# Moving routing work behind the probabilities' copy in steps 2 to 4, place marks behind the maxima in step 7, and the first tokens' turn in step 8

## The chip, the cores and the metric

One core of one Trainium2 chip runs the whole program. The metric is device time in microseconds (us) of one execution; the median of three executions stands for the kernel. A change of this kernel can be told from none from about 1% on, which is 13.5 us.

## What is computed

Two transformer layers on a tensor of 4 sequences x 512 tokens x 256. Cut to what matters here, layer 0 is:

```python
xn = layernorm(x)
attn    = softmax(causal(rope(xn Wq) @ rope(xn Wk).T / sqrt(128))) @ (xn Wv) @ Wo   # 16 heads of 128
scores  = softmax(xn @ gate_w.T)                    # 64 experts
w, idx  = top_k(scores, 6)
# every expert gets up to 64 of its tokens, in token order:
eo      = (silu(gx @ Wgate[e]) * (gx @ Wup[e])) @ Wdown[e]
x = x + attn + sum_k w_k * eo[slot(token, k)] + shared_ffn(xn)
```

Layer 1 (polynomial attention with 16 heads of 16, a ternary feed-forward network, a 4-bit rounding) is not touched by the change.

## The kernel before, in words

Layer 0 is written out by hand as 64 steps, numbered g = 8 i + j. Iteration i is a pair of heads, j runs over four sequences and the two heads of the pair. Every engine has its own program (`attend`, once for each engine) and runs it strictly in order; the engines meet only at semaphores. The step is a software pipeline: in step g TensorE (PE) computes the scores of head g-1 (L1597, L1598), the query and key projections of head g (`mm3`, L1354 to L1356), a first filling (`fill`, n = 0: half of the values, or half of the output projection L1583), the transposes of the probabilities of head g-2 (L1634), a second filling (n = 1), and the attention product of head g-2 (L1654). Beside it

- VectorE (DVE) takes the row maxima of the scores (L1059), multiplies and adds the rotary terms (L1069, L1078, L1089), and copies one third of the transposed probabilities out of PSUM (L1103, tile `pT`); the other two thirds are ScalarE's (L727).
- ScalarE (ACT) takes the exponentials once it has the maxima (L702), then copies the swapped halves of queries and keys (L717, L718), the values (L664) and `pT`.
- GpSimd (POOL) does the crossed rotary product (L524), divides the probabilities (L531), and issues the indirect DMAs that gather tokens for the experts (L501).

In iteration 0 (steps 0 to 7) the routing of the experts runs in between. `inner_chores` (L940) stand inside a step, `chores` (L938) behind one: the gates' softmax (`expert_probs`, step 2), the best six (`best_experts`, behind step 2), one-hot hits of six choices (`name_experts`, step 3, L883 and L885), their sum `mask` (`mark_experts`, behind step 3, L889 and L891), the places of tokens in their experts' lists, which PE counts from `mask` (`count_places`, step 4 in two halves, L1386 and L1387) and DVE reads (`read_places`, `places`, L857), and the slots (`slots`, L926). Behind step 6, `find_places` makes the position of every choice and `mark_places(0)` the one-hot places of the first three choices (L910, tile `place`); `mark_places(1)` follows in step 7, at `point(0, 7, 0)`. PE turns hits and places into a list of tokens for every slot in two halves (`sum_tokens`, L1401), and `slot_tokens`, behind step 7, makes the indices `ids` of it (L929 to L935).

From `ids` on, two queues start: SP loads the shared and the first experts' weights (L435, L436, L416, L417), and POOL gathers the first 128 tokens (tile `gx`). In step 8, the first with experts, PE turns them (`turn_tokens`, L1519), DVE copies the result out (tile `gxT`, L1082), PE multiplies with the gate and up weights (`gate_up`, L1530), ACT and DVE apply silu, and PE multiplies with the down weights behind the attention product (`down`, L1536). Steps 8 to 39 each serve two experts in this way.

PE's program waits at the first instruction that isn't ready, and all behind it waits too. The lines that matter are these: PE's attention product needs `pT` of both copying engines, the scores of the next step overwrite the banks that `pT` is copied from, the maxima of the next step stand on DVE behind all routing work of this one, and ACT's exponentials behind these maxima.

Of the kernel before, what the change touches and what calls it, by code (L numbers as in the profile page):

```python
# [16 lines left out]
B, S, D = 4, 512, 256  # L17
# [31 lines left out]
PER = B * 2  # L49
# [114 lines left out]
def build(nc, a, out):  # L164

    ctx = ExitStack()
    with ctx:
# [650 lines left out]
        def _(dve):  # L818
# [94 lines left out]
            def find_places():  # L913

                slots(4)
                dve.wait_ge(slot_read, TOPK)
                chain.then(v.scalar_tensor_tensor(cpos[:], idxf[:, :, 0:TOPK].rearrange("p t k -> p k t"), -float(CAP), slotf[:], ALU.mult, ALU.add))
                chain.then(v.tensor_scalar(cposb[:], cpos[:], float(SLOTS), None, ALU.add))
                v.tensor_scalar(hit, hit, row1[:, 0:1], None, ALU.mult).then_inc(hit_rows, 1)
                mark_places(0)  # L920

# [20 lines left out]
            def point(i, j, n):  # L942
                if (i, j, n) == (0, PER - 1, 0):
                    mark_places(1)
                if (i, j, n) == (PAIRS - 1, PER - 1, 3):
                    normalise(0)
                if (i, j, n) == (PAIRS, 0, 6):
                    low_rows(0)
                if (i, j, n) == (PAIRS, 1, 6):
                    dve.wait_ge(table_ld, TABLES)  # L950
                    dve.wait_ge(combined, GATHERS)
                    rotate(0, 0)
                if (i, j, n) == (PAIRS, 1, 4):
                    rotate(0, 1)
                if (i, j, n) == (PAIRS, 2, 5):
                    rotate(0, 2)
                    rotate(0, 3)
                if (i, j, n) == (PAIRS, 3, 4):
                    head_means(0)
# [23 lines left out]
            def add_outputs(g, j, n, combine):  # L983
# [4 lines left out]
                if combine:  # L988
                    need(dve, combined, gathered_half(g - 1) if n else gathered(g - 1))
                v.tensor_tensor(rows, rows, bank(2), ALU.add).then_inc(out_add, 1)  # L990

            def combine_rows(g, first, end, outputs):
# [56 lines left out]
            def attend(i, j, project=True, experts=False, shared=False):  # L1049
# [25 lines left out]
                if project:  # L1075
# [3 lines left out]
                    point(i, j, 2)  # L1079
                    if experts:  # L1080
                        dve.wait_ge(gxT_ps, g - PER * EXPERTS_AT + 1)
                        v.tensor_copy(gxT[:].rearrange("p k c -> p (k c)"), bank(6, 0, D)).then_inc(gxT_rdy, 1)  # L1082
                if j % 2 and (inner or g >= 5):
                    add_outputs(g, j, 0, combine)
                if project:
# [8 lines left out]
                    point(i, j, 3)  # L1094
                if isinstance(i, int) and (i, j) in inner_chores:
                    inner_chores[i, j]()
                point(i, j, 6)
                if combine:
                    combine_rows(g - 1, gathered(g - 1), gathered_half(g - 1), g - 4)
                if inner or 2 <= g <= STEPS + 1:  # L1100
                    dve.wait_ge(pT_ps, 3 * (g - 2) + 2)
                    need(dve, ctx_ps, g - 2)
                    v.tensor_copy(pT[:, 512:1024], ps[:, 4 * 512:5 * 512]).then_inc(pT_dve, 1)  # L1103
                point(i, j, 4)
                if experts:
# [243 lines left out]
        def _(pe):  # L1349
# [140 lines left out]
            def point(i, j, n):  # L1490
                if isinstance(i, int) and i == 0 and j == PER - 1 and n in (1, 4):
                    sum_tokens(n // 4)
                if (i, j, n) == (PAIRS, 0, 0):
# [92 lines left out]
            def attend(i, j, project=True, experts=False, shared=False):  # L1586
# [17 lines left out]
                if project:  # L1604
# [10 lines left out]
                    point(i, j, 1)  # L1615
                    if experts:
                        turn_tokens(q, u, PER // 2 * (i - EXPERTS_AT) + j // 2 + 1)
# [6 lines left out]
                if inner or 2 <= g <= STEPS + 1:  # L1624
# [3 lines left out]
                    for blocks in ((0,), (1, 3), (2,)):  # L1628
# [6 lines left out]
                        last.then_inc(pT_ps, 1)  # L1635
                    point(i, j, 3)
                if experts:
                    gate_up(q, u, PER // 2 * (i - EXPERTS_AT) + j // 2 + 1)
# [168 lines left out]
```

## Time and profile before

| what | us |
|---|---|
| three executions, median (lowest, highest) | 1347.14 (1341.13, 1354.38) |
| profiled execution, its own time | 1346.18 |
| its span, from first to last instruction | 1344.4 |
| PE busy in the span | 1191.1 (89%) |
| DVE, POOL, ACT busy | 876.5, 687.5, 669.1 |
| mean granted TensorE clock | 0.946 of full speed |

The profiled execution lies 1 us below the median, and 1.8 us of its time lie outside the span. Busy shares are means over all stages; the change touches only the stretch from about 70 to 190 us, steps 2 to 8, so that stretch is read by itself. A row of the timeline gives the start in us, the duration in us, engine, line, operation, tiles and count; in brackets stand the idle time of the engine ahead of it and who ended it. A row that merges several instructions gives their whole duration. A row of windows gives the stretch and its length, then busy us and instructions of PE, PE's weight loads, DVE, ACT and POOL, the granted clock of PE as a share of 2.4 GHz, the busy share of the DMA engines, and GB/s.

### The profile page before, as it was taken

The numbers are of one execution on the slowest core, as the hardware profiler recorded it, in microseconds if no ns is written. First come the engines' busy times: TensorE is split into PE (matmuls) and PEld (weight loads), VectorE is DVE, ScalarE is ACT, GpSimd is POOL, SyncE is SP. The second block draws the span as 40 slices with busy tenths as digits, with TensorE's granted clock in tenths as the row PEclk, the third lists the DMA queues.
The fourth block names the chain that finished last, engine by engine and source line by source line (L and its number), as shares of the span: only waits on it lengthen the run. The fifth ranks groups of instructions, "written<-read, shape, count | busy, mean of one in ns | idle before, by whom it ended". The sixth has DMA issues, their size and how long they took to land. (4 is left out here: it accounts for less than half of the span.)

```text
span 1344.4 us, 20687 instructions
## 1 busy us (share of the span) xinstructions
PE 1191.1 (89%) x7312; PEld 882.6 (66%) x7312; DVE 876.5 (65%) x1504; ACT 669.1 (50%) x1407; POOL 687.5 (51%) x704
## 2 busy tenths in 40 slices
PE   3959789999999999999999999899985888788785
PEld 2737667777777777777877777666763555555452
DVE  5386755565665665656888876667765656757364
ACT  2325444555445445455444446565525557384642
POOL 1246444554545555545766567667843426253425
PEclk9789889999999999999999999999997889899796
DMA  6000022211212221130131113223300000000001
GB/s 223 1 0 1 1 87 85 74 52 60 100 53 76 83 73 56 45 115 13 40 133 40 40 30 74 35 33 63 53 12 0 1 1 1 1 1 1 1 1 63
DMA packets 27848, 61.33 MB, mean 46 GB/s; under 512 B 5729, under 2 KB 12386, under 8 KB 27490
## 3 DMA queue, kind: packets, MB, share of 16 engines
q1 hardware_dynamic: 18690, 38.58, 8.4%
q0 software_dynamic: 7760, 21.11, 7.3%
q8 instruction: 59, 0.97, 0.3%
q10 hardware_dynamic: 1296, 0.31, 0.1%
q14 instruction: 43, 0.35, 0.1%
HBM read 51.60 MB, written 8.39 MB: 45 GB/s over the span
## 5 line engine op out<-in xcount | busy, mean ns | idle before, releaser
L531 POOL TENSOR_SCALAR pr<-pr,rl 128x128 f32<-128x128 f32 (+3 forms) x256 | 205.4, 814 | 3.9 <-DVE rl L1074 3.2
L524 POOL TENSOR_TENSOR qs<-qs,rope_q 128x512 f32<-128x512 f32 x64 | 82.5, 1289 | 232.0 <-ACT qs L718 232.0
L702 ACT ACTIVATE pr<-ps,nmax 128x128 f32<-128x128 f32 (+3 forms) x256 | 132.6, 526 | 137.3 <-DVE nmax L1059 137.1
L1597 PE MATMUL ps<-kr,qr 128*128 128x128 f32 (+3 forms) x512 | 179.8, 474 | 0.0
L1654 PE MATMUL ps<-pT,vt 128*128 128x512 f32 (+3 forms) x512 | 152.2, 437 | 16.2 <-DVE pT L1103 14.1
L1654 PEld LDWEIGHTS ps<-pT,vt 128*128 128x128 f32 x512 | 94.0, 191 | 72.7 <-issue 33.3
L595 POOL TENSOR_SCALAR_AFFINE_SELECT sq<-sq 128x512 f32<-128x512 f32 (+1 forms) x48 | 54.0, 1126 | 167.8 <-ACT sq L775 167.8
L1059 DVE TENSOR_REDUCE nmax<-ps 128x1 f32<-128x128 f32 (+3 forms) x256 | 113.9, 484 | 38.7 <-PE ps L1598 33.6
L1583 PE MATMUL ps<-wo,ctxT 128*128 128x256 f32 x512 | 125.2, 388 | 11.1 <-DVE acc L990 11.1
L738 ACT COPY ctxT<-ps 128x512 f32<-128x512 f32 x64 | 37.6, 587 | 187.9 <-PE ps L1654 187.9
L1069 DVE TENSOR_TENSOR qr<-ps,rope_q 128x512 f32<-128x512 f32 x64 | 44.1, 689 | 129.1 <-ACT qs L718 57.0
L775 ACT ACTIVATE sq<-ps 128x1024 f32<-128x1024 f32 x80 | 79.0, 1033 | 76.8 <-PE ps L1689 76.7
L1583 PEld LDWEIGHTS ps<-wo,ctxT 128*128 128x128 f32 x512 | 94.8, 193 | 25.4 <-DVE acc L990 13.4
L1354 PE MATMUL ps<-xT_hi,w_hi 128*128 128x512 f32 x256 | 106.8, 417 | 3.4 <-DVE w_lo L1125 3.4
L515 POOL DMA_INDIRECT grow<-expert_rows,slot x96 | 95.5, 995 | 25.8 <-issue 25.8
L1229 DVE TENSOR_TENSOR sq<-sq 128x2048 f32<-128x2048 f32 x32 | 81.9, 2560 | 38.1 <-POOL sq L595 37.2
L1597 PEld LDWEIGHTS ps<-kr,qr 128*128 128x128 f32 x512 | 79.9, 197 | 36.2 <-issue 28.1
L1355 PE MATMUL ps<-xT_lo,w_hi 128*128 128x512 f32 x256 | 101.9, 398 | 0.0
L1356 PE MATMUL ps<-xT_hi,w_lo 128*128 128x512 f32 x256 | 101.7, 397 | 0.0
L727 ACT COPY pT<-ps 128x512 f32<-128x512 f32 (+1 forms) x128 | 59.6, 483 | 51.6 <-PE ps L1634 49.5
L1634 PE MATMUL ps<-ident,pr 128*128 128x128 f32 x640 | 81.1, 274 | 4.2 <-ACT pr L702 4.2
L505 POOL DMA_DIRECT2D expert_rows<-eo x32 | 19.8, 620 | 124.9 <-DVE eo L1117 124.9
(232 smaller groups left out, 2914.9 us busy)
## 6 DMA issues: line engine op xcount, KB each, us to landing
wgu<-in_wgu SPq DMA_DIRECT2D x32, 384.0 KB, 3.3
wraw<-in_wqkv SPq DMA_DIRECT2D x9, 768.0 KB, 4.5
wdn<-in_wdn SPq DMA_DIRECT2D x32, 192.0 KB, 3.5
expert_rows<-eo POOLq DMA_DIRECT2D x32, 128.0 KB, 3.2
acc<-in_x SPq DMA_DIRECT2D x4, 512.0 KB, 6.4
xn_rows<-xn SPq DMA_DIRECT2D x4, 512.0 KB, 3.4
wo<-in_wo SPq DMA_DIRECT2D x8, 256.0 KB, 2.6
grow<-expert_rows,slot POOLq DMA_INDIRECT x96, 3.8
```

The lines of the kernel that those rows point to most:

```text
L515: nc.gpsimd.indirect_dma_start(grow[:, n % GATHER_RING, :], None, eo_dram, bass.IndirectOffsetOnAxis(ap=slot[:, t, k:k + 1], axis=0)).then ...
L524: nc.gpsimd.tensor_tensor(t[:], t[:], table[:, 1, :], ALU.mult).then_inc(crossed, 1)
L531: nc.gpsimd.tensor_scalar(row, row, rl[:, qb:qb + 1], 1.0, ALU.mult, ALU.mult).then_inc(norm_rdy, 1)
L702: nc.scalar.activation(pr[(j - 1) % 2][:, c:c + n], ps[:, 3 * 512 + c:3 * 512 + c + n], ACT.Exp, bias=nmax[:, qb:qb + 1], accum_out=lsum[: ...
L1059: ins = v.tensor_reduce(nmax[:, qb:qb + 1], ps[:, 3 * 512 + c:3 * 512 + c + n], AX.X, ALU.max, negate=True)
L1229: v.tensor_tensor(power, power, power, ALU.mult).then_inc(a_rdy, 1)
L1354: mm(o, l_hi, r_hi, start=start, stop=False)
L1355: mm(o, l_hi, r_lo, start=False, stop=False)
L1356: return mm(o, l_lo, r_hi, start=False, stop=stop)
L1583: last = mm(bank(2, t % 2 * D, (t % 2 + 1) * D), ctxT[(j - 5 + h) % 4][:, t * P:(t + 1) * P], wo[:, h, :], start=h == 0, stop=h == 1)
L1597: mm(ps[:, 3 * 512 + c:3 * 512 + c + n], qr[:, qb * P:(qb + 1) * P], kr[:, 0:n], start=True, stop=False)
L1654: last = mm(bank(7, kb * P, S), unit_v[:, kb, hh * HD:(hh + 1) * HD], pT[:, c:c + w], start=n == 0, stop=n == 3)
```

## The change

Four edits, none of which adds or removes an arithmetic instruction.

1. The `inner_chores` of DVE (steps 2, 3 and 4) stand behind DVE's copy of `pT` and no longer ahead of it.
2. `mark_places(0)` leaves the end of `find_places` and stands behind the maxima of step 7; `mark_places(1)` goes from there to behind the `pT` copy of step 7.
3. PE's `sum_tokens` of both halves stand later in step 7: the first behind the transposes, the second behind the attention product.
4. In step 8 alone, PE turns the gathered tokens behind the transposes and not ahead of the first filling, and DVE's copy of them stands behind `pT`. In the later steps with experts, nothing is moved.

```diff
                 v.tensor_scalar(hit, hit, row1[:, 0:1], None, ALU.mult).then_inc(hit_rows, 1)
-                mark_places(0)
...
                 if (i, j, n) == (0, PER - 1, 0):
+                    mark_places(0)
+                if (i, j, n) == (0, PER - 1, 4):
                     mark_places(1)
...
+            def copy_tokens(g):
+                dve.wait_ge(gxT_ps, g - PER * EXPERTS_AT + 1)
+                v.tensor_copy(gxT[:].rearrange("p k c -> p (k c)"), bank(6, 0, D)).then_inc(gxT_rdy, 1)
...
-                    if experts:
-                        dve.wait_ge(gxT_ps, g - PER * EXPERTS_AT + 1)
-                        v.tensor_copy(gxT[:].rearrange("p k c -> p (k c)"), bank(6, 0, D)).then_inc(gxT_rdy, 1)
+                    if experts and g > PER * EXPERTS_AT:
+                        copy_tokens(g)
...
-                if isinstance(i, int) and (i, j) in inner_chores:
-                    inner_chores[i, j]()
                 point(i, j, 6)
...
                     v.tensor_copy(pT[:, 512:1024], ps[:, 4 * 512:5 * 512]).then_inc(pT_dve, 1)
+                if (i, j) in inner_chores:
+                    inner_chores[i, j]()
+                if g == PER * EXPERTS_AT:
+                    copy_tokens(g)
                 point(i, j, 4)
...
             def point(i, j, n):
-                if isinstance(i, int) and i == 0 and j == PER - 1 and n in (1, 4):
-                    sum_tokens(n // 4)
+                if isinstance(i, int) and i == 0 and j == PER - 1 and n in (3, 5):
+                    sum_tokens(n // 5)
...
                     point(i, j, 1)
-                    if experts:
+                    if experts and q:
                         turn_tokens(q, u, PER // 2 * (i - EXPERTS_AT) + j // 2 + 1)
...
                     point(i, j, 3)
+                if experts and not q:
+                    turn_tokens(q, u, 1)
                 if experts:
                     gate_up(q, u, PER // 2 * (i - EXPERTS_AT) + j // 2 + 1)
```

How instructions stand on DVE in step 3, before and then now (hits are the one-hot choices, mask their sum, nmax the maxima of step 4, the last row of each):

```order
L1089 TENSOR_TENSOR kr<-kr,ks 128x512
L883 CAST idxf<-idx 128x128
L885 TENSOR_TENSOR hits<-iota_e,idxf 128x1024 x6
L1103 COPY pT<-ps 128x512
L889 TENSOR_TENSOR mask<-hits 128x1024
L891 TENSOR_TENSOR mask<-mask,hits 128x1024 x4
L1059 TENSOR_REDUCE nmax<-ps 128x1 x4
```

```order
L1093 TENSOR_TENSOR kr<-kr,ks 128x512
L1105 COPY pT<-ps 128x512
L883 CAST idxf<-idx 128x128
L885 TENSOR_TENSOR hits<-iota_e,idxf 128x1024 x6
L889 TENSOR_TENSOR mask<-hits 128x1024
L891 TENSOR_TENSOR mask<-mask,hits 128x1024 x4
L1064 TENSOR_REDUCE nmax<-ps 128x1 x4
```

The copy of `pT` went ahead of seven routing instructions; between `kr` and the maxima stand the same instructions as before. Steps 2 and 4 change in the same way.

On DVE, from the end of step 6 to the copy of step 7's output sums (place holds one half of the one-hot places, nmax the maxima of step 7), before and then now:

```order
L919 TENSOR_SCALAR hits<-hits,row 128x6144
L910 TENSOR_TENSOR place<-cposb,iota_c 128x3072
L1059 TENSOR_REDUCE nmax<-ps 128x1 x4
L910 TENSOR_TENSOR place<-cposb,iota_c 128x3072
L1069 TENSOR_TENSOR qr<-ps,rope_q 128x512
L1074 RECIPROCAL rl<-lsum 128x4
L1078 TENSOR_TENSOR kr<-ps,rope_k 128x512
L990 TENSOR_TENSOR acc<-acc,ps 128x512
L1089 TENSOR_TENSOR qr<-qr,qs 128x512
L1089 TENSOR_TENSOR kr<-kr,ks 128x512
L1103 COPY pT<-ps 128x512
L990 TENSOR_TENSOR acc<-acc,ps 128x512
```

```order
L919 TENSOR_SCALAR hits<-hits,row 128x6144
L1064 TENSOR_REDUCE nmax<-ps 128x1 x4
L910 TENSOR_TENSOR place<-cposb,iota_c 128x3072
L1074 TENSOR_TENSOR qr<-ps,rope_q 128x512
L1079 RECIPROCAL rl<-lsum 128x4
L1083 TENSOR_TENSOR kr<-ps,rope_k 128x512
L991 TENSOR_TENSOR acc<-acc,ps 128x512
L1093 TENSOR_TENSOR qr<-qr,qs 128x512
L1093 TENSOR_TENSOR kr<-kr,ks 128x512
L1105 COPY pT<-ps 128x512
L910 TENSOR_TENSOR place<-cposb,iota_c 128x3072
L991 TENSOR_TENSOR acc<-acc,ps 128x512
```

One mark stands between the maxima and `qr` where two stood around the maxima; the second is now behind `pT`.

On PE, step 7 behind its projections (hits with place are the sums of the tokens, wo the output filling, the first row of pr the transposes, pT the attention product), before and then now:

```order
L1401 MATMUL ps<-hits,place 64x64 x96
L1583 MATMUL ps<-wo,ctxT 128x256 x4
L1634 MATMUL ps<-ident,pr 128x128 x10
L1583 MATMUL ps<-wo,ctxT 128x256 x4
L1401 MATMUL ps<-hits,place 64x64 x96
L1654 MATMUL ps<-pT,vt 128x512
```

```order
L1589 MATMUL ps<-wo,ctxT 128x256 x4
L1640 MATMUL ps<-ident,pr 128x128 x10
L1407 MATMUL ps<-hits,place 64x64 x96
L1589 MATMUL ps<-wo,ctxT 128x256 x4
L1662 MATMUL ps<-pT,vt 128x512
L1662 MATMUL ps<-pT,vt 128x256
L1662 MATMUL ps<-pT,vt 128x384
L1662 MATMUL ps<-pT,vt 128x128
L1407 MATMUL ps<-hits,place 64x64 x96
```

The first half of the sums went behind the transposes, the second from ahead of the attention product to behind it, where it is the last work of the step. In step 8 the two matmuls that turn `gx` move behind the twelve of the first filling and the ten transposes, directly ahead of `gate_up`.

## Rows read from the trace of the kernel before

**Rows 1.** Windows: busy time of each engine, granted PE clock, DMA, steady steps.
```profile
200.00:400.00 200.00, 200.00 (x1184) 154.61 (x1183) 122.05 (x247) 99.36 (x243) 105.34 (x127) 1.00 0.21 71
```

**Rows 2.** Waits of PE, 60 to 200 us: total us, times, longest.
```profile
PE ps L1654 <- DVE pT L1103: 11.7, 2, 9.1
PE ps L1519 <- DMA gx<-xn_rows,ids_now: 5.7, 1, 5.7
PE ps L1401 <- DVE place L910: 5.2, 1, 5.2
```

**Rows 3.** Timeline of DVE, steps 2 to 4.
```profile
80.26 1.68 DVE L1059 TENSOR_REDUCE nmax<-ps 128x1 f32<-128x128 f32 x4
...
88.27 7.80 DVE L885 TENSOR_TENSOR hits<-iota_e,idxf 128x1024 bf16<-128x1024 f32 x6
96.11 0.69 DVE L1103 COPY pT<-ps 128x512 f32<-128x512 f32 x1
...
97.43 2.87 DVE L891 TENSOR_TENSOR mask<-mask,hits 128x1024 bf16<-128x1024 bf16 x4
100.57 0.62 DVE L1059 TENSOR_REDUCE nmax<-ps 128x1 f32<-128x128 f32 x2 [0.26 <-PE ps L1598]
```

**Rows 4.** Timeline of ACT, steps 3 and 4.
```profile
83.09 0.58 ACT L717 COPY qs<-ps 64x512 f32<-64x512 f32 x1
...
104.18 0.58 ACT L717 COPY qs<-ps 64x512 f32<-64x512 f32 x1
...
108.13 0.59 ACT L664 COPY vt<-ps 128x512 f32<-128x512 f32 x1 [1.43 <-PE ps L1356]
```

**Rows 5.** Timeline of PE, steps 4 to 8.
```profile
110.37 2.32 PE L1654 MATMUL ps<-pT,vt 128*128 128x512 f32 x8
...
155.06 2.77 PE L1401 MATMUL ps<-hits,place 128*64 128x64 bf16 x96 [5.20 <-DVE place L910]
...
163.61 1.71 PE L1401 MATMUL ps<-hits,place 128*64 128x64 bf16 x96
...
178.76 0.69 PE L1519 MATMUL ps<-ident,gx 128*128 128x128 f32 x2 [5.68 <-DMA gx<-xn_rows,ids_now]
...
183.50 1.49 PE L1530 MATMUL ps<-gxT,wgu 128*96 128x64 f32 x16
...
188.55 0.65 PE L1536 MATMUL ps<-wdn,hid 96*64 96x256 f32 x4
```

**Rows 6.** Timeline of DVE, steps 7 and 8.
```profile
151.56 3.35 DVE L910 TENSOR_TENSOR place<-cposb,iota_c 128x3072 bf16<-128x3072 bf16 x1
154.83 1.68 DVE L1059 TENSOR_REDUCE nmax<-ps 128x1 f32<-128x128 f32 x4
156.43 3.35 DVE L910 TENSOR_TENSOR place<-cposb,iota_c 128x3072 bf16<-128x3072 bf16 x1
...
163.22 0.68 DVE L1103 COPY pT<-ps 128x512 f32<-128x512 f32 x1
...
168.84 0.69 DVE L1125 TENSOR_TENSOR w_lo<-wraw,w_hi 128x512 fp32r<-128x512 f32 x1 [4.36 <-ACT w_hi L660]
...
170.24 0.19 DVE L935 TENSOR_TENSOR ids<-idf,occ 128x32 uint32<-128x32 f32 x1
...
179.49 0.42 DVE L1082 COPY gxT<-ps 128x256 f32<-128x256 f32 x1 [3.13 <-PE ps L1519]
```

**Rows 7.** Timeline of POOL, step 7.
```profile
158.93 1.98 POOL L524 TENSOR_TENSOR qs<-qs,rope_q 128x512 f32<-128x512 f32 x1 [14.61 <-ACT qs L718]
160.87 1.27 POOL L524 TENSOR_TENSOR ks<-ks,rope_k 128x512 f32<-128x512 f32 x1
162.13 3.00 POOL L531 TENSOR_SCALAR pr<-pr,rl 128x128 f32<-128x128 f32 x4
```

**Rows 8.** Windows, columns as in Rows 1, around PE's long wait of step 3.
```profile
91.00:93.00 2.00, 0.00 (x0) 0.00 (x0) 2.00 (x2) 0.00 (x0) 2.00 (x2) 0.50 0.00 0
...
101.00:103.00 2.00, 2.00 (x9) 1.04 (x8) 1.10 (x3) 1.59 (x6) 0.00 (x0) 0.97 0.00 0
```

## The prediction

> **What bounds the kernel now.** I read the waits of PE first, then the timelines of DVE, ACT and PE through steps 2 to 8, then windows of the clock. PE is the engine that counts: from 200 to 400 us it is busy for 200.00 of 200 us [rows 1]. So a step that ends earlier before 200 us hands its gain on to all that follows, and nothing later has room to swallow it. Ahead of that stretch PE waits in four places: twice for DVE's copy of `pT` (11.7 us, the longer one 9.1), once for `place` (5.2), once for the gathered tokens (5.7) [rows 2]. The four edits aim at these 22.6 us. The question is how much of them PE can use, and for that the reader has to look at DVE: in steps 2 and 3 its routing rows stand back to back without a bracket, so DVE has no idle time there [rows 3].
>
> **Step 2: nothing.** PE gets `pT` some 2.6 us earlier (11.7 less 9.1) [rows 2] and finishes the scores and projections of step 3 earlier. But the maxima of step 3 start at 80.26 with no bracket [rows 3]: DVE reaches them after the same instructions, and ACT's exponentials, its swap copies and PE's transposes all follow these maxima. I take 0. The cover is PE's slack to the maxima.
>
> **Steps 3 and 4: 2.2 us.** The copy, 0.69 us, now goes ahead of the hits. They end 0.6 us later than the 96.07 of the trace, the masks where they ended (97.43 + 2.87 = 100.30), since the copy stood between. So 9.1 us of waiting on PE become a wait of PE for the masks, not a gain of 9.1. What is gained stands behind:
> - The maxima of step 4 found their scores late (bracket 0.26 at 100.57, and two more behind it). Now the scores are long done, and four maxima run back to back in 1.68, as at 80.26 [rows 3]. There ACT's first swap copy came 2.83 us after the first maximum (83.09 - 80.26). So it comes at 100.35 + 2.83 = 103.2, not 104.18: 1.0 us.
> - ACT then waited 1.43 us for the values at 108.13 [rows 4], as PE had its projections still to do. Now PE has done them ahead of the masks, and that wait goes: 2.4 us together.
> - I subtract 0.2 for the clock. PE now idles some 5 us ahead of the counting of places, about 95.3 to 100.3: the copy ends at 88.6, and half an attention product (1.2) with scores and projections (5.4, worked out under step 8) ends 6.6 us behind it. In the trace the clock stood at 0.50, 1.2 GHz, in the wait of step 3, and was back at 0.97 between 101 and 103 us, PE having resumed behind the copy that ended at 96.80 [rows 3, 8]. Half clock lengthens counting, half the values and the transposes by some 2 us, most of which lies beside ACT's copies.
>
> So the attention product at 110.37 [rows 5] comes at 108.2, and the second counting, `places`, the maxima of step 5, and steps 5 and 6 with it. Bounds: 0 (another DVE or ACT row takes the place) to 2.4.
>
> **Step 7: 3.0 us.** In the trace's times: the maxima start where the first mark did, 151.6 rather than 154.83 [rows 6]. That is one mark, 3.3 us, on the way to the exponentials. The first mark follows from 153.3 to 156.6 (maxima 1.68, mark 3.35), then `qr` and all up to `pT`, which were behind two marks and the maxima and are now behind one mark and the maxima: 3.1 us earlier (mark ends 156.6, not 159.78). `pT` thus ends at 163.22 + 0.68 - 3.1 = 160.8, the second mark at 164.2, the second sums (1.71 [rows 5]) at 166.0. That is later than the 165.3 of today, but PE's attention product (2.32) has gone ahead of them, so ACT and `w_lo` (168.84, waiting 4.36 for ACT) come earlier and no longer hold `ids`. Four short DVE instructions follow the sums, 0.9 us (from the end of `w_lo`, 169.53, to 170.43) [rows 6]; `ids` ends at 167.0 rather than 170.43, 3.4 us earlier. PE's wait of 5.20 [rows 5] is gone, what is late next is the second mark.
>
> POOL may hold that mark. At 158.93 POOL's product took 1.98 us, the next one 1.27 [rows 7]: it ended its work 0.7 us late, just by as much as it lay beside the mark that ended at 159.78 [rows 6]. The second mark will meet POOL's divisions instead (four, 3.00 us, from about 162.13 - 3.0 on). At worst it waits for the one in progress, 0.8 us: 2.6 us for the step. I take 3.0. Bounds: 1.5 (the mark behind two divisions) to 3.4.
>
> The Trainium skill, "SBUF — State Buffer", section "Who interferes with whom", states for this case that a VectorE instruction with two inputs in SBUF and a GpSimd instruction that reads SBUF exclude one another for a whole instruction. The two rows above agree for POOL as the loser; by the rule the sum would be the 2.6 of the one held mark, or 3.4 if the mark starts first.
>
> **Step 8: 3.6 us.** The gather and the weights start from `ids`, so both shift with it. In the trace the tokens land at 178.76, after 5.68 us of waiting; then come turn, first values and transposes, partly at half clock, `gate_up` at 183.50 and `down` at 188.55 [rows 5], 9.8 us behind the landing. Now values and transposes are done in the wait (4.05 us from 179.45 to 183.50, most of it at half clock, so 2.0 to 2.7 at full; I take 2.6), and behind the landing stand the turn and DVE's copy, 1.15 us (178.76 to 179.91, rows 5 and 6), and then the same 5.05 us from `gate_up` to `down`: 6.2 us. Gain 9.8 - 6.2 = 3.6. PE's way there: the sums end at 166.0 to 166.8; scores and projections took 5.4, from the end of the attention product (165.32 + 2.32) to 173.08, where the wait of 5.68 began; then 2.6. It ends at 174.0 to 174.8, just before the tokens at 175.3 to 176.2: hardly any idle time, so no fall of the clock. Exposed is the turn-around over DVE, 1.15 us, which had work beside it; it is in the sum. Bounds: 2.0 (DVE still busy with `pT` as the tokens land) to 5.0.
>
> **Sum.** 2.2 + 3.0 + 3.6 = 8.8 us, out of 22.6 us of waits. 1346.18 - 8.8 = 1337.4. The profiled execution is 1.0 us below the median of the runs shown, so a median may come out at 1338.4 as well. Sums of the bounds: 3.5 to 10.8 us, 1335.4 to 1342.7.
>
> **Rivals.**
> - *DVE and ACT hide the first part.* Steps 3 and 4 give 0, as step 2 does, for DVE has not one instruction less. For it: the unbracketed rows of DVE [rows 3]. Against: the brackets behind 100.57 and ACT's 1.43 [rows 4]. Time: 1346.18 - 6.6 = 1339.6. Chance 0.22.
> - *The waits go in full.* PE gets back all 22.6 us [rows 2]: 1323.6. Against: the masks and the maxima on DVE. Chance 0.08.
> - *Given back later.* A wait behind 190 us takes the gain, and the time stays at 1346. Against: the full row of 200 to 400 us [rows 1]. Chance 0.06.
> - *Slower: the clock stays low.* PE's idle time ahead of the masks, about 5 us, is as long as the waits in which the clock fell to 1.2 GHz [rows 8], and after it PE works in short pieces. If it then stays low through steps 4 to 7, every us of PE work that bounds costs another one. The change turns slower once that is more than 8.8 us of work; with ten bound us in each of two steps the time is 1337.4 + 20 = 1357. Against: the clock was back some 5 us after PE had resumed in step 3 [rows 8]. Chance 0.04. The Trainium skill, "TensorE: Matmul & The Clock Gate", section "Part 1: The HAM clock gate", states that an idle stretch halves the clock until the engine has again been busy for a while; by that rule, with which rows 8 agree, only the 0.2 us in the sum would be lost.
>
> **How the numbers follow.** The forecast has the rest, 0.60. A difference of 1% (13.5 us) is about what a measurement of this kernel can tell from no change. Faster by more than that needs the full waits (0.08) or bounds that all come out high, with runs that differ among themselves by 13 us (0.04): 0.12. Slower by over 1% is the clock's case, 0.04. Within 1%: 0.84. The range reaches from 1330, half way from the lower bound to the full waits, to 1347, the case in which all is given back; it leaves out most of the first and the last rival.
>
> **What would show each step.** After the change: PE waiting for masks (about 5 us ahead of L1386's first matmul) and no longer for `pT`; the maxima of step 3 still at 80.3; ACT's first swap copy of step 4 near 103.2; attention of step 4 near 108.2; in step 7 maxima directly behind the scaling of the hits, then one mark; `ids` 5 us ahead of today, near 165.2; the tokens' landing near 173.6 with PE idle for under 2 us; `down` of step 8 near 179.8. The prediction is wrong if the maxima of step 3 move, if the second mark takes over 4.5 us, if PE idles for more than 2 us ahead of the turn, or if the gain at `down` is not found again in the span.

## The result, and the profile after

| | us |
|---|---|
| kernel before, median of 20 executions (lowest, highest) | 1346.16 (1339.26, 1355.08) |
| changed kernel, median of 20 executions (lowest, highest) | 1337.17 (1331.77, 1344.81) |
| ratio, 95% interval | 0.9928 [0.9911, 0.9945] |
| profiled execution after, its own time; span | 1335.14; 1333.4 |
| PE, DVE, POOL, ACT busy | 1193.3 (89%), 874.5, 692.0, 667.6 |

By the ratio the gain is 9.7 us (7.4 to 12.0), while the two medians lie 9.0 us apart; 8.8 were forecast, and the class is "within 1%". The engines did no other work than before. What changed are the waits of PE between 60 and 200 us (total us, times, longest), which answer to [rows 2]:

```profile
PE ps L1640 <- ACT pr L702: 7.2, 2, 4.3
PE ps L1393 <- DVE mask L891: 4.1, 1, 4.1
...
PE ps L1536 <- DVE gxT L995: 1.6, 1, 1.6
PE ps L1407 <- DVE place L910: 0.9, 1, 0.9
...
PE ps L1525 <- DMA gx<-xn_rows,ids_now: 0.2, 1, 0.2
```

The 11.7 us for `pT` are gone, and 4.1 us for `mask` and a longer wait for ACT's exponentials (L702, 2.2 us before) stand in their place. The waits for `place` (5.2) and for the tokens (5.7) are nearly gone. A table of waits doesn't tell what this was worth. For that the two traces need a common zero: executions differ by some us before the first edit acts. I take the start of the last rotary sum of step 2, which stands ahead of all that moves. It is the first row here, DVE of the kernel before:

```profile
70.64 0.68 DVE L1089 TENSOR_TENSOR kr<-kr,ks 128x512 f32<-128x512 f32 x1
```

and DVE of the changed kernel, steps 2 to 4, the rows that answer to [rows 3]:

```profile
68.33 0.68 DVE L1093 TENSOR_TENSOR kr<-kr,ks 128x512 f32<-128x512 f32 x1
...
77.73 1.69 DVE L1064 TENSOR_REDUCE nmax<-ps 128x1 f32<-128x128 f32 x4
...
85.40 0.68 DVE L1105 COPY pT<-ps 128x512 f32<-128x512 f32 x1
...
86.24 7.58 DVE L885 TENSOR_TENSOR hits<-iota_e,idxf 128x1024 bf16<-128x1024 f32 x6
...
94.58 2.87 DVE L891 TENSOR_TENSOR mask<-mask,hits 128x1024 bf16<-128x1024 bf16 x4
97.37 1.68 DVE L1064 TENSOR_REDUCE nmax<-ps 128x1 f32<-128x128 f32 x4
```

This execution was 2.31 us ahead (70.64 - 68.33) before the change could act, and 2.31 is taken off every gain below. DVE is again without a bracket from the hits to the maxima of step 4; those now come in one row, where [rows 3] had a bracket ahead of the third. ACT of the changed kernel in step 4, answering to [rows 4]:

```profile
100.19 0.58 ACT L717 COPY qs<-ps 64x512 f32<-64x512 f32 x1
...
102.61 0.59 ACT L664 COPY vt<-ps 128x512 f32<-128x512 f32 x1
```

The bracket of 1.43 us ahead of `vt` is gone. PE of the changed kernel, steps 4 to 8, answering to [rows 5]:

```profile
104.77 2.32 PE L1662 MATMUL ps<-pT,vt 128*128 128x512 f32 x8
...
155.09 2.32 PE L1662 MATMUL ps<-pT,vt 128*128 128x512 f32 x8
158.34 1.71 PE L1407 MATMUL ps<-hits,place 128*64 128x64 bf16 x96 [0.93 <-DVE place L910]
...
168.34 0.44 PE L1525 MATMUL ps<-ident,gx 128*128 128x128 f32 x2 [0.20 <-DMA gx<-xn_rows,ids_now]
170.36 1.57 PE L1536 MATMUL ps<-gxT,wgu 128*96 128x64 f32 x16 [1.58 <-DVE gxT L995]
...
175.50 0.65 PE L1542 MATMUL ps<-wdn,hid 96*64 96x256 f32 x4
```

DVE of the changed kernel, steps 7 and 8, answering to [rows 6], and POOL, answering to [rows 7] (the four divisions, and the third of them by itself):

```profile
145.94 1.68 DVE L1064 TENSOR_REDUCE nmax<-ps 128x1 f32<-128x128 f32 x4
147.54 3.35 DVE L910 TENSOR_TENSOR place<-cposb,iota_c 128x3072 bf16<-128x3072 bf16 x1
...
154.34 0.68 DVE L1105 COPY pT<-ps 128x512 f32<-128x512 f32 x1
154.94 3.34 DVE L910 TENSOR_TENSOR place<-cposb,iota_c 128x3072 bf16<-128x3072 bf16 x1
...
160.76 0.19 DVE L934 TENSOR_TENSOR ids<-idf,occ 128x32 uint32<-128x32 f32 x1
...
167.58 1.19 DVE L1093 TENSOR_TENSOR qr<-qr,qs 128x512 f32<-128x512 f32 x1
...
169.90 0.41 DVE L995 COPY gxT<-ps 128x256 f32<-128x256 f32 x1
```

```profile
153.25 6.72 POOL L531 TENSOR_SCALAR pr<-pr,rl 128x128 f32<-128x128 f32 x4
...
155.01 3.73 POOL L531 TENSOR_SCALAR pr<-pr,rl 128x384 f32<-128x384 f32 x1
```

The gain grows along the program as follows: 3.3 us at the attention product of step 4 (110.37 - 104.77 - 2.31), 7.2 us at the end of `ids` (170.43 - 160.95 - 2.31), 10.7 us at `down` (188.55 - 175.50 - 2.31). It then stands still, as PE's full rows [rows 1] said. ACT's first and a late copy of an attention result, the kernel before and then the changed one:

```profile
188.66 0.59 ACT L738 COPY ctxT<-ps 128x512 f32<-128x512 f32 x1 [1.57 <-PE ps L1654]
...
743.52 0.59 ACT L738 COPY ctxT<-ps 128x512 f32<-128x512 f32 x1 [1.78 <-PE ps L1654]
```

```profile
175.60 0.59 ACT L738 COPY ctxT<-ps 128x512 f32<-128x512 f32 x1 [1.57 <-PE ps L1662]
...
730.41 0.59 ACT L738 COPY ctxT<-ps 128x512 f32<-128x512 f32 x1 [1.78 <-PE ps L1662]
```

13.06 us apart at step 8 and 13.11 some 555 us later. The rest of the program then took 2.1 of them back in this pair (the spans differ by 11.0). In the profiles of the other runs this rest was between 0.6 us shorter and 8.4 us longer than in the kernel before. Two profiles of one kernel (edits 2 and 3 below) differ there by 5.0 us, so I take it for scatter of the executions; that most of them lie on the longer side is not explained.

### The profile page after: what moved, and what is told of

Same layout as the page of the kernel before. It is cut to its first block and busy times, and to the rows that moved or that the text cites. A ratio compares the mean times of both kernels' runs of the same rounds, so it can differ in the third digit from the quotient of the medians.

```text
span 1333.4 us, 20686 instructions
## 1 busy us (share of the span) xinstructions
PE 1193.3 (89%) x7312; PEld 885.2 (66%) x7312; DVE 874.5 (66%) x1504; ACT 667.6 (50%) x1407; POOL 692.0 (52%) x704
## 5 line engine op out<-in xcount | busy, mean ns | idle before, releaser
L531 POOL TENSOR_SCALAR pr<-pr,rl 128x128 f32<-128x128 f32 (+3 forms) x256 | 209.3, 830 | 3.9 <-DVE rl L1079 3.2
L702 ACT ACTIVATE pr<-ps,nmax 128x128 f32<-128x128 f32 (+3 forms) x256 | 132.1, 524 | 141.1 <-DVE nmax L1064 141.0
L1603 PE MATMUL ps<-kr,qr 128*128 128x128 f32 (+3 forms) x512 | 177.0, 468 | 0.0
L1589 PE MATMUL ps<-wo,ctxT 128*128 128x256 f32 x512 | 125.5, 389 | 10.9 <-DVE acc L991 10.9
L1640 PEld LDWEIGHTS ps<-ident,pr 128*128 128x128 f32 x640 | 74.2, 143 | 14.4 <-issue 11.1
```

What stands on the lines that cost most here:

```text
L531: nc.gpsimd.tensor_scalar(row, row, rl[:, qb:qb + 1], 1.0, ALU.mult, ALU.mult).then_inc(norm_rdy, 1)
L702: nc.scalar.activation(pr[(j - 1) % 2][:, c:c + n], ps[:, 3 * 512 + c:3 * 512 + c + n], ACT.Exp, bias=nmax[:, qb:qb + 1], accum_out=lsum[: ...
L1589: last = mm(bank(2, t % 2 * D, (t % 2 + 1) * D), ctxT[(j - 5 + h) % 4][:, t * P:(t + 1) * P], wo[:, h, :], start=h == 0, stop=h == 1)
L1603: mm(ps[:, 3 * 512 + c:3 * 512 + c + n], qr[:, qb * P:(qb + 1) * P], kr[:, 0:n], start=True, stop=False)
L1640: last = mm(ps[:, o:o + P], pr[j % 2][:, s:s + P], ident[:], is_transpose=True, start=True, stop=True)
```

## The experiments

The theory had three parts: the maxima and ACT come earlier in step 4, `ids` comes earlier in step 7, and the later turn shortens step 8. The rival to the last: the turn is worth nothing, and step 8 shrinks only because PE's wait there gets short. Every kernel was read at the same places, with its own zero at the last rotary sum of step 2. Gains are against the profiled execution before, in us; `ids` to `down` is the length of that stretch, 18.12 before. One piece of it scatters by itself: from `ids` to the turn of the landed tokens it took 8.3 us before, 7.4 in the first profile of the changed kernel, and 6.9 to 8.7 in all profiles in which PE waited for the tokens. So a difference of under 1 us in this column can be the landing alone.

| kernel | gain at `ids` | `ids` to `down` | gain at `down` | timed ratio [95%] |
|---|---|---|---|---|
| changed kernel | 7.2 | 14.55 | 10.7 | 0.9928 [0.9911, 0.9945] |
| the same, again | 7.2 | 17.74 | 7.6 | 0.9924 [0.9896, 0.9951] |
| the same, third | 7.2 | 14.52 | 10.8 | 0.9910 [0.9878, 0.9942] |
| edit 1 alone | 3.3 | 16.93 | 4.5 | 0.9986 [0.9959, 1.0014] |
| edits 2 and 3 alone | 4.1 | 15.43 | 6.8 | 0.9982 [0.9957, 1.0007] |
| the same, again | 4.2 | 15.21 | 7.1 | 0.9941 [0.9920, 0.9961] |
| edit 4 alone | 0.0 | 17.40 | 0.7 | 1.0007 [0.9987, 1.0027] |
| edits 1 to 3 | 7.2 | 16.98 | 8.3 | 0.9914 [0.9888, 0.9941] |
| all four, second sums early | 3.0 | 16.98 | 4.1 | 0.9999 [0.9978, 1.0021] |
| routing still later | 10.1 | 14.53 | 13.6 | 0.9901 [0.9866, 0.9935] |
| and early copy of the tokens | 10.9 | 14.77 | 14.2 | 0.9895 [0.9851, 0.9939] |
| the same, again | 11.4 | 13.24 | 16.3 | 0.9865 [0.9830, 0.9900] |
| and shared weights later | 12.0 | 13.04 | 17.0 | 0.9879 [0.9844, 0.9913] |

**Edit 1 alone** (against the kernel before):

```diff
-                if isinstance(i, int) and (i, j) in inner_chores:
-                    inner_chores[i, j]()
                 point(i, j, 6)
...
                     v.tensor_copy(pT[:, 512:1024], ps[:, 4 * 512:5 * 512]).then_inc(pT_dve, 1)
+                if (i, j) in inner_chores:
+                    inner_chores[i, j]()
```

> Edit 1 alone (routing work of steps 2 to 4 behind the copy of pT). My theory: DVE's masks and maxima bound, so of PE's 11.7 us of waiting for pT only what the interleaved maxima and ACT's wait for the values cost comes back: the attention product of step 4 comes 2.2 to 3.3 us earlier (against the end of step 2's rotary sums), the time is 2 to 3.5 us below before (ratio 0.9975 to 0.9985), and the waits of steps 7 and 8 stay (5.2 and 5.7 us). Rival, the waits go in full: 9 to 11.7 us below. Rival, DVE hides it all: 0, maxima of step 4 where they were.

Measured: 3.3 us at `ids`, the same 3.3 that the changed kernel has at the attention product of step 4. PE's waits in it, 60 to 200 us:

```profile
PE ps L1401 <- DVE place L910: 5.2, 1, 5.2
...
PE ps L1519 <- DMA gx<-xn_rows,ids_now: 4.3, 1, 4.3
PE ps L1387 <- DVE mask L891: 4.0, 1, 4.0
```

The wait for `pT` is gone and the one for `mask` is there, while the waits of steps 7 and 8 stay. So the first part gives 3.3 us, whatever the others do. The 1.2 us more at `down` come from the tokens, which were turned 6.9 us behind `ids` here and 8.3 before. Timed it gave 1.9 us (a loss of 1.9 to a gain of 5.5).

**Edits 2 and 3 alone** (marks and sums of step 7):

```diff
                 v.tensor_scalar(hit, hit, row1[:, 0:1], None, ALU.mult).then_inc(hit_rows, 1)
-                mark_places(0)
...
                 if (i, j, n) == (0, PER - 1, 0):
+                    mark_places(0)
+                if (i, j, n) == (0, PER - 1, 4):
                     mark_places(1)
...
-                if isinstance(i, int) and i == 0 and j == PER - 1 and n in (1, 4):
-                    sum_tokens(n // 4)
+                if isinstance(i, int) and i == 0 and j == PER - 1 and n in (3, 5):
+                    sum_tokens(n // 5)
```

> Edits 2 and 3 alone (place marks behind the maxima and behind pT, the sums later on PE). My theory: the indices end 3.0 to 3.9 us earlier against the end of the hits' scaling, the tokens land as much earlier, and as the turn stands where it stood, down of step 8 follows 9.8 us behind the landing, or up to 1.5 us less if PE's wait for the tokens gets too short for its clock to fall: the time is 3 to 5.5 us below before. Rival, the second mark is held by POOL and the indices come less than 1.5 us earlier: under 1.5 us. Rival, the waits go in full: 5.2 us for the place alone, with nothing left for the mark behind pT.

Measured: 4.1 us at `ids`; with the 3.3 of edit 1 that makes 7.4, and the changed kernel has 7.2. The parts add up there. The stretch to `down` came out 2.7 us shorter too, without edit 4: 0.7 of it is the landing, and 2.0 lie between the turn and `gate_up`, which took 2.78 us and not 4.74. Its PE around the landing:

```profile
169.02 0.44 PE L1520 MATMUL ps<-ident,gx 128*128 128x128 f32 x2 [2.89 <-DMA gx<-xn_rows,ids_now]
170.71 1.25 PE L1635 MATMUL ps<-ident,pr 128*128 128x128 f32 x10
```

A window behind the landing in the kernel before, and one in this kernel (columns as in [rows 1]):

```profile
180.00:182.00 2.00, 2.00 (x11) 2.00 (x11) 1.11 (x2) 0.00 (x0) 0.00 (x0) 0.50 0.00 0
```

```profile
170.00:172.00 2.00, 2.00 (x21) 2.00 (x20) 1.42 (x3) 1.04 (x2) 1.68 (x2) 1.00 0.00 0
```

The ten transposes take 1.25 us behind this wait of 2.89, at a granted clock of 1.00. The wait before was 5.68 [rows 5], and behind it the granted clock was 0.50. This is the first sign for the rival.

**Edit 4 alone** (the turn of step 8):

```diff
-                    if experts:
-                        dve.wait_ge(gxT_ps, g - PER * EXPERTS_AT + 1)
-                        v.tensor_copy(gxT[:].rearrange("p k c -> p (k c)"), bank(6, 0, D)).then_inc(gxT_rdy, 1)
+                    if experts and g > PER * EXPERTS_AT:
+                        copy_tokens(g)
...
+                if g == PER * EXPERTS_AT:
+                    copy_tokens(g)
...
-                    if experts:
+                    if experts and q:
                         turn_tokens(q, u, PER // 2 * (i - EXPERTS_AT) + j // 2 + 1)
...
+                if experts and not q:
+                    turn_tokens(q, u, 1)
```

> Edit 4 alone (the first tokens' turn behind the transposes in step 8). My theory: the tokens land when they did, PE waits for them about 3 us behind the transposes instead of 5.7 ahead of them, and down follows the landing by 6.2 us instead of 9.8 (7.1 if DVE is still busy with pT): the time is 2 to 3.6 us below before, 2 if the clock falls in the wait. Rival, the turn-around over DVE costs what the cover gave: 0 to 1 us. Rival, the wait of 5.7 us goes in full: 5.7 us below.

Measured: no gain in the time, 0.9 us slower (1.7 faster to 3.6 slower), and 0.7 us of gain at `down`. PE in step 8:

```profile
178.42 0.44 PE L1524 MATMUL ps<-ident,gx 128*128 128x128 f32 x2 [2.15 <-DMA gx<-xn_rows,ids_now]
180.21 2.75 PE L1535 MATMUL ps<-gxT,wgu 128*96 128x64 f32 x16 [1.36 <-DVE gxT L994]
```

The values and transposes were done in the wait, as predicted, and the wait fell to 2.15. But a second one, 1.36 us for DVE's copy, follows it at once, and then `gate_up` took 2.75 us instead of 1.49 [rows 5]: half clock (0.50 between 181 and 187 us), now on work that counts. What the edit gives, the second wait and the clock take.

**Edits 1 to 3, without 4** (the changed kernel with the edit above undone):

> Edits 1 to 3 without edit 4. Theory, that edit 4 gives little once edits 2 and 3 have shortened the wait for the tokens: PE waits about 2.9 us for them, as with edits 2 and 3 alone, then turn to down takes 7.8 us at the full clock against 7.2 in the changed kernel, so down comes 0.7 us later than there; if the clock falls in that wait, 9.8 us and 2.6 later. The time is 7 to 10 us below before. Rival, the 3.6 us that the prediction put to edit 4 are its own: down 3.6 us later than in the changed kernel, 5 to 7 us below before.

Measured: 0.9914, beside the changed kernel's 0.9924 on the same chip. Edit 4 is worth nothing that the times can show here either. PE at the landing, and a window behind it:

```profile
167.53 0.44 PE L1520 MATMUL ps<-ident,gx 128*128 128x128 f32 x2 [2.82 <-DMA gx<-xn_rows,ids_now]
```

```profile
170.00:172.00 2.00, 2.00 (x12) 2.00 (x12) 0.69 (x1) 1.09 (x3) 0.27 (x1) 0.50 0.00 0
```

Behind this wait of 2.82 us the clock did fall.

**All four, but the second sums ahead of the attention product**, where they stood before:

```diff
-                if isinstance(i, int) and i == 0 and j == PER - 1 and n in (3, 5):
-                    sum_tokens(n // 5)
+                if isinstance(i, int) and i == 0 and j == PER - 1 and n in (3, 4):
+                    sum_tokens(n // 4)
```

> The changed kernel with the second half of the sums ahead of the attention product of step 7 again, its mark left behind pT. My theory, that the attention product must go ahead of these sums because ACT's copy of it holds the weights' split w_lo and w_lo the indices: PE waits some 3 us for the second mark, the attention product ends 5 us later, the indices about 4.4 us later than in the changed kernel, and all behind shifts by 4 to 4.5 us: the time is 4 to 6.5 us below before instead of 9 to 11. Rival, the order of sums and attention is free as the second mark is late for both: indices and time as in the changed kernel.

Measured: 0.9999, nothing is left in the time. The trace keeps 3.0 us at `ids`, about the 3.3 of edit 1, so what is gone there is the gain of edits 2 and 3. Its PE and its DVE in step 7:

```profile
158.38 1.71 PE L1407 MATMUL ps<-hits,place 128*64 128x64 bf16 x96 [2.92 <-DVE place L910]
160.02 2.42 PE L1662 MATMUL ps<-pT,vt 128*128 128x512 f32 x8
```

```profile
163.62 0.69 DVE L1131 TENSOR_TENSOR w_lo<-wraw,w_hi 128x512 fp32r<-128x512 f32 x1 [4.69 <-ACT w_hi L660]
...
165.01 0.19 DVE L934 TENSOR_TENSOR ids<-idf,occ 128x32 uint32<-128x32 f32 x1
```

The sums start at the same time as in the changed kernel (158.34), yet `ids` comes 4.2 us later (165.01 against 160.76; the zeros agree to 0.04). DVE stands in `w_lo` for ACT, which waits for the attention product behind the sums. The moved mark pays only together with this one move on PE: `ids` is queued on DVE behind work that hangs on the attention product.

**The changed kernel again**, twice:

> The changed kernel once more, beside the three runs below. In its first profile down of step 8 came 10.7 us earlier than before (against step 2's rotary sums), while edits 1, 2 with 3, and 4 alone gave 4.5, 6.8 and 0.7 there. Theory: the placement of the head is a matter of instructions and comes again within 0.5 us, unless the clock falls in another wait, and the time is 8 to 11 us below before. Rival, the first 20 runs were lucky: 4 to 7 us below, as the three edits alone came out 2 to 4 us slower than their traces of the head say.

> The changed kernel a third time, as the base of the two others. Theory: the indices 7.2 us earlier than before within 0.3 us; from the indices to down of step 8, 14.5 us if the clock stays at its upper level, 17.7 if it falls in the short waits ahead of gate_up; the time is 8 to 11 us below before. Rival, the stretch behind the indices has one length: 14.5 or 17.7 within 0.3 us, whatever the clock.

Measured: 0.9924 and 0.9910, and a gain at `ids` of 7.2 both times, yet `ids` to `down` took 17.74 in the one and 14.52 in the other. PE of the former in step 8, and windows (columns as in [rows 1]) of it and of the first profile of the same program:

```profile
171.78 0.44 PE L1525 MATMUL ps<-ident,gx 128*128 128x128 f32 x2 [0.49 <-DMA gx<-xn_rows,ids_now]
173.50 2.77 PE L1536 MATMUL ps<-gxT,wgu 128*96 128x64 f32 x16 [1.29 <-DVE gxT L995]
```

```profile
172.00:174.00 2.00, 0.71 (x6) 0.50 (x4) 1.45 (x3) 0.00 (x0) 2.00 (x4) 0.90 0.01 2
174.00:176.00 2.00, 2.00 (x15) 2.00 (x15) 0.00 (x0) 0.00 (x0) 0.36 (x1) 0.50 0.00 0
```

```profile
170.00:172.00 2.00, 1.64 (x18) 1.64 (x19) 0.30 (x1) 0.03 (x1) 1.22 (x2) 1.00 0.00 0
```

PE idled 0.49 + 1.29 = 1.78 us here and 0.20 + 1.58 = 1.78 us there; once the clock fell to 1.2 GHz and once it held at 2.4. The difference is 3.2 us of step 8. In the third profile the two pieces were 0.99 and 0.78 us, and the clock held.

**Edits 2 and 3 again**, as their timed 2.4 us were less than the 6.8 that the trace shows at `down`:

> The kernel of e2_marks (edits 2 and 3 alone) once more, to settle why its timed gain (0.9982, interval 0.9957 to 1.0007: 2.4 us, 0 to 6) was smaller than the gain that its profile showed at the start of the down product of step 8 (6.8 us). Theory: what is gained by step 8 reaches the end, and the timed 2.4 us was the scatter of the runs; then the ratio comes out near 1 - 6.8/1346 = 0.995, and the offset against before at the end of step 8 is found again at 740 us. Rival: with the steps 3 and 4 unchanged, something behind step 8 (a clock that falls more often, layer 1) takes 4 us back in most executions; then the ratio is again near 0.998. Between 0.9965 and 0.9975 it stays open.

Measured: 0.9941, 7.9 us (5.3 to 10.8), and 7.1 at `down`. In this timing the gain of step 8 reaches the end, and the first one came out lower; the two intervals just overlap. Edit 1, edits 2 and 3, edit 4 and the early sums were first timed on one chip, on which the changed kernel did not run; the kernel before took 1344.32 us there and 1346.16 to 1349.70 in the other timings. So for the other three kernels I go by the trace for the size. Whether the chip or chance made the first timing low stays open.

**Routing still later.** DVE has no idle time from the hits to the maxima of step 4 in the changed kernel, so more can go behind maxima: the best six behind those of step 3, the masks behind those of step 4, and the first counting on PE behind the transposes of step 4:

```diff
-            chores = {(0, 0): lambda: read_scores(0), (0, 1): lambda: read_scores(1), (0, 2): best_experts, (0, 3): mark_experts,
+            chores = {(0, 0): lambda: read_scores(0), (0, 1): lambda: read_scores(1), 
...
+                if (i, j, n) == (0, 3, 0):
+                    best_experts()
+                if (i, j, n) == (0, 4, 0):
+                    mark_experts()
...
-                if not inner and g == 4:
-                    count_places(0)
...
+                if not inner and g == 4:
+                    count_places(0)
```

> The changed kernel with best_experts and mark_experts moved too, from ahead of the maxima of steps 3 and 4 to behind them, and the first counting on PE behind the transposes of step 4. Theory, that DVE's idle 2.4 us between maxima and rotary products of each of these steps is what is left to gain, with rotary sums that meet POOL less: the attention product of step 4 comes 4 to 6 us earlier than in the changed kernel, all behind with it, and the time is 13 to 17 us below before. Rival, DVE's whole work up to the masks bounds and its idle time only moves: 0 to 1 us on the changed kernel. Rival that ends worse: PE's transposes or the counting now wait for masks that come later: 1 to 2 us slower than the changed kernel.

Measured: 2.9 us more at `ids` than the changed kernel, ratio 0.9901, 13.3 us below before. The attention product of step 4 came 3.4 us earlier than in the changed kernel, less than the 4 to 6 expected.

**And the early copy of the tokens**: DVE copies `gxT` ahead of the rotary sums of step 8 again, and the slots of the last choices stand behind the maxima of step 6:

```diff
-                      (0, 4): places, (0, 5): lambda: (slots(0), slots(2)), (0, 6): find_places, (0, 7): slot_tokens}
+                      (0, 4): places, (0, 5): lambda: slots(0), (0, 6): find_places, (0, 7): slot_tokens}
...
+                if (i, j, n) == (0, 6, 0):
+                    slots(2)
...
-                    if experts and g > PER * EXPERTS_AT:
+                    if experts:
                         copy_tokens(g)
...
-                if g == PER * EXPERTS_AT:
-                    copy_tokens(g)
```

> As x1_later, with two more: DVE's copy of the turned tokens of step 8 ahead of the rotary sums (the turn on PE stays late), and the second two slots of step 5 behind the maxima of step 6. Theory: gate_up follows the turn by 1.2 us instead of 2.0, and the slots fill the idle time of step 6: 0.8 and 0.5 to 1.5 us on x1_later, 14 to 18 us below before. Rival, DVE then waits for the turn ahead of the rotary sums, as before the change, and the copy of pT is late for the attention product: no gain or a loss of up to 1 us.

> x2_later_copy once more, beside the changed kernel: its indices came 3.7 us earlier than in the changed kernel (both against step 2's rotary sums). Theory: 3 to 5 us below the changed kernel, the head the same within 0.5 us up to the indices, and behind these different by up to 3 us with the clock and the tokens' landing. Rival, the first time was luck: the same as the changed kernel within 1.5 us.

Measured: 0.9895 and 0.9865. In the second, PE's chain behind the tokens, and DVE's copy, are these rows:

```profile
163.06 0.44 PE L1529 MATMUL ps<-ident,gx 128*128 128x128 f32 x2
164.02 1.57 PE L1540 MATMUL ps<-gxT,wgu 128*96 128x64 f32 x16 [0.52 <-DVE gxT L1001]
```

```profile
163.54 0.42 DVE L1001 COPY gxT<-ps 128x256 f32<-128x256 f32 x1 [0.89 <-PE ps L1529]
```

Turn to `gate_up` takes 0.96 us, where the changed kernel needs 2.02 (168.34 to 170.36), so 1.1 of its 1.58 us of waiting were DVE's order: `gxT` stood behind two rotary sums and `pT`. This version came out faster than the changed kernel both times: its medians are 1331.94 and 1331.71 us where the changed kernel's on the same chips are 1339.57 and 1339.69. By the ratios the difference is 4 and 6 us, and the intervals of each pair overlap.

**And the shared weights later**, so that the first gather lands beside less traffic:

```diff
-            sp.dma_start(sw[:], a["sgu"]).then_inc(sw_ld, 16)
-            sp.dma_start(sdw[:], a["sdw"]).then_inc(sw_ld, 16)
...
+                if i == EXPERTS_AT:
+                    sp.dma_start(sw[:], a["sgu"]).then_inc(sw_ld, 16)
+                    sp.dma_start(sdw[:], a["sdw"]).then_inc(sw_ld, 16)
```

> As x2_later_copy, with the loads of the shared experts' weights (sw and sdw, 0.58 MB, first used in step 40) issued behind the first eight steps with experts instead of ahead of the first experts' weights. Theory, that the first gather lands 7 to 8.7 us behind the indices, against 2.9 for later ones, because 1.75 MB of weights are on their way beside it: with a third of them gone it lands 1.5 to 2.5 us sooner, PE's wait for the tokens (1.5 us in x2_later_copy) goes, and down of step 8 comes 1 to 2 us earlier against the indices: 0.5 to 1.5 us below x2_later_copy, 14 to 18 us below before. Rival, the landing is set by the indirect gather itself: landing and time as in x2_later_copy.

Measured: 0.9879, 1333.34 us, beside the 0.9865 of the kernel without it on the same chip. From `ids` to the turn it took 7.0 us, against 7.1 and 8.7 in the two profiles without this move and 6.9 with edit 1 alone, so an effect of the weights on the landing is not shown. PE's wait for the tokens was gone here, but in the second profile without the move as well.

## Why the prediction was right, and where it was not

**What bounds: right.** The gain at `down` stood unchanged 555 us later, so "given back later" falls, and so does "the waits go in full": 22.6 us of waits gave 10.7.

**Step 2: right.** The maxima of step 3 moved by 0.22 us (77.73 - 68.33 against 80.26 - 70.64), where 0 was forecast.

**Steps 3 and 4: right mechanism, the term too small.** 3.3 us against 2.2 (bounds 0 to 2.4). The wait of 9.1 us became one of 4.1 for the masks. The first swap copy came 1.7 us earlier (104.18 - 100.19 - 2.31), where 1.0 stood: the step began 0.2 earlier, the hits took 7.58 and not 7.80 us, the cast ahead of them 0.21 and not 0.31, and the maxima followed the masks without a gap. Another 1.6 came from ACT's waits (1.4 forecast). The 0.2 for the clock did not appear, though the clock did fall, as windows of the changed kernel show:

```profile
97.00:99.00 2.00, 1.49 (x31) 1.49 (x32) 2.00 (x5) 0.98 (x5) 0.00 (x0) 0.68 0.03 8
99.00:101.00 2.00, 2.00 (x17) 2.00 (x15) 0.05 (x1) 1.95 (x6) 0.00 (x0) 0.50 0.00 0
101.00:103.00 2.00, 1.87 (x16) 1.63 (x15) 1.08 (x3) 1.93 (x4) 1.54 (x2) 0.97 0.00 0
```

Most of the half clock lay beside ACT's exponentials and copies (ACT busy 1.95 of 2 us in the window at 0.50). As 3.3 us were gained, "DVE and ACT hide the first part" falls, and as the clock was back at 0.97 from 101 to 103 us, so does "the clock stays low". Edit 1 alone confirms the 3.3.

**Step 7: right mechanism, the term too small.** From the attention product of step 4 to `ids` came another 3.9 us against 3.0 (bounds to 3.4). The maxima moved as forecast (3.3). The other 0.5 are small: `pT`, the second mark and the instructions up to `ids` each came 0.1 to 0.2 us earlier than reckoned. The 0.4 us that the forecast subtracted for POOL were not lost: the second mark took 3.34 us, as free as before, and POOL's four divisions took 6.72 instead of 3.00 [rows 7]. The third division was issued at 155.01, 0.07 us behind the mark's start (154.94), and lasted 3.73 us, beyond the mark's end (158.28): this is the case of the mark that starts first. The same division took 3.73 us in all eleven profiles with the second mark behind `pT`, and 0.58 or 0.59 in the three others. The Trainium skill, "SBUF — State Buffer", section "Who interferes with whom", has it that such two instructions hold each other off for a whole instruction; the trace agrees, with POOL as the loser, and nobody waited for POOL here. The early sums show that the order on PE (second sums last) was needed for the gain of this step.

**Step 8: the step that failed.** The forecast put 3.6 us down to edit 4: "Now values and transposes are done in the wait". In the first profile the stretch from `ids` to `down` did shrink by 3.57, but most of that comes without the edit. The tokens were turned 0.9 us sooner behind `ids` (7.4 and not 8.3), which is the scatter of their landing. From the turn to `gate_up` it took 2.02 us and not 4.74. Of these 2.7 us, 2.0 are the clock's: with edits 2 and 3 alone, where nothing but the clock differs in that piece, it took 2.78 us. Edit 4 is left with 0.8. Alone it shrinks the stretch by 0.7, and in the times it shows no gain with or without the others.

What the forecast had wrong is what it compared with. It took the 9.8 us from the landing to `down` as they were, at half clock, though edits 2 and 3 shorten the wait that they follow. In the kernel before, `ids` ended 2.8 us behind PE's last work of step 7 (167.64 to 170.43); in the changed order they end 0.9 behind it (160.05 to 160.95). So the wait of 5.68 us for the tokens is 2.7 to 2.9 without edit 4, and behind it the clock held in two profiles of three. There the turn to `down` takes 7.8 us. The other side of the sum, 6.2, was near what can come: 6.35 in the third profile of the changed kernel. Where the clock held, edit 4 is worth 0.7 to 0.9 us from `ids` to `down` (14.55 and 14.52, against 15.43 and 15.21 without it); where it fell, the edit costs 0.8 (17.74 against 16.98).

The Trainium skill, "TensorE: Matmul & The Clock Gate", section "Part 1: The HAM clock gate", states that an idle stretch halves the clock until the engine has been busy again; the trace agrees (0.50 behind the 5.68 us), and shows that two idle pieces of 1.78 us together may do it or not. The forecast's "exposed is the turn-around over DVE, 1.15 us" was 2.02 in the first profile, as DVE's copy stood behind three other instructions: the lower bound had named DVE as the risk, and the value taken had not. And the text had "hardly any idle time, so no fall of the clock": in one of three profiles of the changed kernel it fell.

So the total was right in part by luck, because errors met: 2.0 us too little in steps 3, 4 and 7, and 3.6 us for an edit that brings under 1, while most of that sum came from a clock that held in two profiles of three and from the landing of the tokens. The signs of being wrong that the prediction named did not show this (the second mark took 3.34 us, PE idled 0.2 to 1.0 us ahead of the turn), as none of them asks what step 8 takes without edit 4.

## What to carry to other kernels

The longest wait of an engine is not the price: read what the engine it waits for has to do in any case, and count only what that one, and the next, do earlier. An edit that moves work into a wait should be run alone, and the other edits without it, since a wait that shrinks for another reason can pay the same sum, and here paid most of it. And on an in-order engine the short instruction that another waits for (here the copy of `gxT`, and `ids` behind `w_lo`) belongs ahead of what merely stands there first.

## What was not expected of the hardware

- The same program with the same 1.78 us of idle time, in two pieces, fell to 1.2 GHz in one profile and held 2.4 GHz in another; it cost 3.2 us. Among waits for the tokens, one of 2.89 us left the clock at full speed (edits 2 and 3 alone) and one of 2.82 did not (edits 1 to 3, where the transposes behind it took 2.34 us and not 1.25).
- POOL's four divisions took 6.72 us beside one mark of DVE and 3.00 without it, while the mark stayed at 3.34. Most of it fell on the one division issued 0.07 us behind the mark's start, 3.73 us instead of 0.58.
- The first gather lands at no fixed distance: in the three profiles of the changed kernel the turn came 7.4, 7.7 and 8.2 us behind `ids`, each time with PE waiting for it.
- Two timings of one kernel can lie further apart than its traces: edits 2 and 3 gave 0.9982 [0.9957, 1.0007] on one chip and 0.9941 [0.9920, 0.9961] on another, while the traces agreed to 0.3 us at `down`. Whether the chip is the reason is not shown.
